# Fused units of a normalise, convolve and mix kernel: 88 of 96 from one fp32 product to three float32r products of two halves

**Profiler page.** How to read it: one execution, slowest core, us unless ns; L and a number is a source line. 1 busy time by engine, 2 the same in 40 slices (tenths; PEclk the granted TensorE clock), 3 DMA queues, 4 the chain that set the end, 5 groups by cost and what they waited for, 6 DMA issues and landing times.

```text
span 332.1 us, 6675 instructions; the slowest of 8 cores (328.5 to 332.1 us)
## 1 busy us (share of the span) xinstructions
PE 294.6 (89%) x2584; PEld 239.8 (72%) x2584; DVE 203.1 (61%) x410; ACT 193.4 (58%) x238; POOL 137.3 (41%) x87
## 2 busy tenths in 40 slices
PE   0125999999979889999999999999999999999992
PEld 0022555557967867986888988999888889889871
DVE  2768989999667166464568797722652552552563
ACT  1029948794587674880893983877948546031020
POOL 4030107875254717598327627537175335000000
PEclk9999999999999999999999999999999999999999
DMA  7999999699165893589689989895047744444446
GB/s 160 293 293 173 173 201 244 127 218 147 48 152 130 182 237 90 157 174 225 190 204 176 293 199 169 248 201 83 2 120 191 189 121 120 118 121 120 118 118 192
DMA packets 42544, 55.78 MB, mean 168 GB/s; under 512 B 4496, under 2 KB 40464, under 8 KB 42512
## 3 DMA queue, kind: packets, MB, share of 16 engines
q1 hardware_dynamic: 41264, 53.78, 72.6%
q10 hardware_dynamic: 1248, 1.57, 1.8%
HBM read 36.46 MB, written 18.87 MB: 167 GB/s over the span
## 4 chain that ended last, share of the span: by engine, by line
PE 70%; DMA 8%; ACT 6%; DVE 5%; POOL 5%; issue 3%; SPq 3%; DVEq 0%; ACTq 0%
PE conv L1232 41%; PE fus L1304 14%; PE conv L1258 12%; DMA xr<-in_x 4%; DMA rest<-in_x 3%; POOL z_lo L566 3%; PE fus L1258 2%; ACT z_f L640 2%; DMA out<-xr 1%; POOL zd L532 1%; ACT zx L649 1%; DVE xr L1015 1%; DVE a_stats L844 1%; ACT z_hi L691 1%; SPq L385 1%
## 5 line engine op out<-in xcount | busy, mean ns | idle before, releaser
L1232 PE MATMUL conv<-z_lo,w_hi 128*128 128x192 f16 (+1 forms) x660 | 163.2, 247 | 0.0
L1232 PE MATMUL conv<-z_hi,w_lo 128*128 128x192 f16 (+1 forms) x660 | 163.2, 247 | 0.0
L1232 PE MATMUL conv<-z_hi,w_hi 128*128 128x192 f16 (+1 forms) x660 | 163.1, 247 | 0.0
L709 ACT ACTIVATE xr<-y 32x384 f32<-32x384 f32 x92 | 50.6, 550 | 72.4 <-DVE y L993 70.1
L1304 PE MATMUL fus<-xr,wx 128*128 128x384 f32 x188 | 72.4, 497 | 5.9 <-DVE xr L1015 5.7
L1232 PEld LDWEIGHTS conv<-z_lo,w_hi 128*128 128x128 f16 x660 | 64.4, 98 | 12.2 <-issue 12.1
L1015 DVE SCALAR_TENSOR_TENSOR xr<-fus,bias,rest 128x384 f32<-128x384 f32 x94 | 56.6, 613 | 26.3 <-PE fus L1304 22.2
L1232 PEld LDWEIGHTS conv<-z_hi,w_hi 128*128 128x128 f16 x660 | 64.8, 98 | 7.2
L1232 PEld LDWEIGHTS conv<-z_hi,w_lo 128*128 128x128 f16 x660 | 64.4, 98 | 0.0
L640 ACT ACTIVATE z_f<-z_f,shf,scl 64x2112 f32<-64x2112 f32 (+2 forms) x28 | 46.3, 1667 | 0.3
L851 DVE BATCH_NORM_STATS2 x_stats<-xr 96x6 f32<-96x512 f32 x72 | 44.1, 673 | 2.9 <-DMA xr<-in_x 2.9
(11 more groups left out here) (139 smaller groups left out, 308.8 us busy)
## 6 DMA issues: line engine op xcount, KB each, us to landing
xr<-in_x SPq DMA_DIRECT2D x60, 288.0 KB, 8.9
out<-xr SPq DMA_DIRECT2D x44, 288.0 KB, 3.7
rest<-in_x SPq DMA_DIRECT2D x48, 96.0 KB, 2.9
out<-xr SPq DMA_DIRECT2D x44, 96.0 KB, 3.6
z_f<-in_x SPq DMA_DIRECT2D x28, 132.0 KB, 9.3
xr<-in_x SPq DMA_DIRECT2D x6, 384.0 KB, 10.8
att_in<-in_x SPq DMA_DIRECT2D x6, 384.0 KB, 10.5
xr<-in_wbase SPq DMA_DIRECT2D x1, 1024.0 KB, 13.5
```

Of the source, the lines that this page charges most:

```text
L709: last = nc.scalar.activation(dst, src, ACT.Copy)
L1232: ins = nc.tensor.matmul(dst[:, :, n0:n1], w, z, start=(first and i == 0 and n == 0), stop=(last and i == len(some) - 1 and n == 2))
```

**Timings so far.**

- time, median of 3: 333.81 us (333.35 to 334.43)
- span of the profiled execution (its slowest core): 332.1 us
- spans of the 8 cores: 328.5 to 332.1 us
- granted TensorE clock, mean of a core: 0.996 to 0.999
- PE, DVE, ACT, POOL busy: 294.6, 203.1, 193.4, 137.3 us
- fused products, PE (`fus<-xr,wx`, two records a unit): x188, 72.4 us
- evacuation of a unit, DVE (`xr<-fus,bias,rest`): x94, 613 ns each

**Computes.**

```python
# x: (16, 64, 192, 192) fp32
def _gn(v, G=32, eps=1e-5): ...          # group norm, two channels a group
def _forward(x, w1, b1, w2, b2, lk_filter, fusion_w, fusion_b):   # ATT = 16
    F_att, F_idt = (x[:, :ATT], x[:, ATT:])
    k = ...                               # 3x3 kernels per image from pooled F_att
    out_dk = ...                          # depthwise 3x3 of F_att with k
    out_lk = ...                          # 13x13 convolution of F_att, 16 to 16 channels
    out = jnp.concatenate([out_lk + out_dk, F_idt], axis=1)
    out = jnp.einsum('bchw,oc->bohw', out, fusion_w) + fusion_b[None, :, None, None]
    return out
x = x + _forward(_gn(x), ...)
```

**Patch.** For the 88 units ahead of the last stage's, ScalarE copies the unit's 384 columns to `x_hi` in float32r, VectorE subtracts that from the unit into `x_lo`, and TensorE multiplies `wx_hi x_hi`, `wx_lo x_hi` and `wx_hi x_lo` into one bank. Four halves' buffers go round. `ahead` sets the slot: ScalarE's copy two slots ahead of the product, VectorE's difference one slot ahead. `wx` is split in the same way once an image. To make room, `wab`, `vprod` and `lk_all` move into other buffers, so the first loads of `rest` wait for the third low part of the middle weights, and the clearing of `rest` moves into stage 2.

```diff
+SPLIT = NQ * (S - 1)
+HALVES = 4
+LEAD_HIGH, LEAD_LOW = 2, 1
...
+def ahead(lead):
+
+    slots = [(s, k) for s in range(2, S) for k in range(NK)]
+    at = {slot: [] for slot in slots}
+    for n, (s, k) in enumerate(slots):
+        for fs, u in fusions(s)[k]:
+            if NQ * fs + u < SPLIT:
+                first = 0 if fs < 1 else slots.index((fs + 1, 0))
+                at[slots[max(n - lead, min(n, first))]].append((fs, u))
+    return at
...
+        def unit_low(engine, eng, fs, at):
+
+            g = NQ * fs + at
+            eng.wait_ge(x_high, g + 1)
+            engine.tensor_tensor(x_lo[:, g % HALVES, :], unit_of(fs, at), x_hi[:, g % HALVES, :], ALU.subtract).then_inc(x_low, 1)
...
             load_raw(sp, 4)
+
+            sp.wait_ge(mids_low, 3)
             for i in range(2):
                 load_rest(i)
...
-            nc.gpsimd.memset(rest[0:XIDT, :, :], 0.0).then_inc(rest_cleared, 1)
...
+                if s == 2:
+                    pool.wait_ge(mids_low, 3)
+                    nc.gpsimd.memset(rest[0:XIDT, :, :], 0.0).then_inc(rest_cleared, 1)
...
+            def unit_high(fs, at):
+
+                g = NQ * fs + at
+                act.wait_ge(placed, 2 * fs + unit_at(fs, at) % 2 + 1)
+                if g >= HALVES:
+                    act.wait_ge(fuse_done, g - HALVES + 1)
+                nc.scalar.activation(x_hi[:, g % HALVES, :], unit_of(fs, at), ACT.Copy).then_inc(x_high, 1)
...
+            high_at = ahead(LEAD_HIGH)
             for s in range(2, S):
                 image, t = divmod(s, T)
-                after = fusions(s)
                 for k in range(NK):
...
+                    for unit in high_at[s, k]:
+                        unit_high(*unit)
...
+                                               op0=ALU.mult, op1=ALU.add).then_inc(wx_ready, 1)
+                dve.wait_ge(wx_ready, b + 1)
+                nc.vector.tensor_copy(wx_hi[:, b, :], wx[:, b, :]).then_inc(wx_high, 1)
+                dve.wait_ge(wx_high, b + 1)
+                nc.vector.tensor_tensor(wx_lo[:, b, :], wx[:, b, :], wx_hi[:, b, :], ALU.subtract).then_inc(x_mix, 1)
...
+            low_at = ahead(LEAD_LOW)
             for s in range(2, S):
                 image, t = divmod(s, T)
                 after = fusions(s)
                 for k in range(NK):
+                    for unit in low_at[s, k]:
+                        unit_low(nc.vector, dve, *unit)
...
+                if g >= SPLIT:
...
+                else:
+                    pe.wait_ge(x_high, g + 1)
                 before = bank_before(g)
                 if before is not None:
 
                     pe.wait_ge(out_ready, before + 1)
+                if g < SPLIT:
+                    top, low = x_hi[:, g % HALVES, :], x_lo[:, g % HALVES, :]
+                    nc.tensor.matmul(fused(g), wx_hi[:, image, :], top, start=True, stop=False)
+                    nc.tensor.matmul(fused(g), wx_lo[:, image, :], top, start=False, stop=False)
+                    pe.wait_ge(x_low, g + 1)
+                    nc.tensor.matmul(fused(g), wx_hi[:, image, :], low, start=False, stop=True).then_inc(fuse_done, 1)
+                    return
```

More of the change, by code:

```diff
@@ L23 @@
 F16 = mybir.dt.float16
+F32R = mybir.dt.float32r
 ALU = mybir.AluOpType
@@ L185, in build @@
         wf = sb("wf", [128, 3, 4, 256])
-        wab = sb("wab", [128, 3, 2, 256])
+        x_hi = sb("x_hi", [128, HALVES, HALF], F32R)
+        x_lo = sb("x_lo", [128, HALVES, HALF], F32R)
+        wx_hi = sb("wx_hi", [128, B, 128], F32R)
+        wx_lo = sb("wx_lo", [128, B, 128], F32R)
         raw_1 = att_in[:, :, :].rearrange("p k n -> p (k n)")[:, 0:ZI * ZC].rearrange("p (i n) -> p i n", i=ZI)
@@ L198, in build @@
         cst = sb("cst", [128, NCONST])
-        lk_all = sb("lk_all", [128, ATT * ATT * LK * LK // 128])
+        lk_all = y[:, :, :, :].rearrange("p q n e -> p (q n e)")[:, 0:ATT * ATT * LK * LK // 128]
         taps = sb("taps", [128, NTAP, NT], F16)
-        vprod = sb("vprod", [128, NTAP, NT])
         vtap = sb("vtap", [128, NTAP])
@@ L234, in build @@
         magdiag = sb("magdiag", [128, 2])
+        spare = (rest[:, :, :].rearrange("p k n -> p (k n)"), att_in[:, :, :].rearrange("p k n -> p (k n)"))
+        wab = [v[:, 0:3 * 2 * 256].rearrange("p (e b n) -> p e b n", e=3, b=2) for v in spare]
+        vprod = [v[:, 3 * 2 * 256:3 * 2 * 256 + NTAP * NT].rearrange("p (n t) -> p n t", t=NT) for v in spare]
         conv = ps("conv", [128, -(-NK // PAIR), 512])
@@ L317, in build @@
         placed_rest = sem("placed_rest")
+        wx_ready = sem("wx_ready")
+        wx_high = sem("wx_high")
+        x_high = sem("x_high")
+        x_low = sem("x_low")
         fuse_done = sem("fuse_done")
@@ L417, in wait_tiles, with unit_of @@
                 eng.wait_ge(x_loaded[m % R], load_count(m))
+        def unit_of(fs, at):
+            u = unit_at(fs, at)
+            return xr[:, load_of(TPS * fs + u // TA) % R, HALF * (u % TA):HALF * (u % TA) + HALF]
+        def unit_low(engine, eng, fs, at):
+            g = NQ * fs + at
+            eng.wait_ge(x_high, g + 1)
+            engine.tensor_tensor(x_lo[:, g % HALVES, :], unit_of(fs, at), x_hi[:, g % HALVES, :], ALU.subtract).then_inc(x_low, 1)
         def of_vector(s, g):
@@ L590, in mids_of @@
                 link(nc.gpsimd.tensor_tensor(wf[:, XS, 1:3, :], wf[:, XE, 1:3, :], wf[:, XO, 1:3, :], ALU.add), mids_ready)
-                link(nc.gpsimd.tensor_tensor(wab[:, :, :, :], wf[:, :, 0:4:2, :], wf[:, :, 1:4:2, :], ALU.add), mids_ready)
-            nc.gpsimd.memset(rest[0:XIDT, :, :], 0.0).then_inc(rest_cleared, 1)
+                link(nc.gpsimd.tensor_tensor(wab[b], wf[:, :, 0:4:2, :], wf[:, :, 1:4:2, :], ALU.add), mids_ready)
             nc.gpsimd.memset(zx[:, XS, :, :], 0.0).then_inc(z_cleared, 1)
@@ L606, in _ @@
             nc.gpsimd.tensor_tensor(eab, ef[:, :, 0:4:2, :], ef[:, :, 1:4:2, :], ALU.add).then_inc(edge_sums, 1)
-            link(nc.gpsimd.tensor_tensor(wab[:, :, :, :], wf[:, :, 0:4:2, :], wf[:, :, 1:4:2, :], ALU.add), mids_ready)
+            link(nc.gpsimd.tensor_tensor(wab[0], wf[:, :, 0:4:2, :], wf[:, :, 1:4:2, :], ALU.add), mids_ready)
             pool.wait_ge(pair_loaded, 16)
@@ L618, in _ @@
             act.dma_start(cst[:, 0:MIX], consts[:, 0:MIX]).then_inc(const_loaded, 16)
-            act.dma_start(lk_all[:, :], lkflat).then_inc(lk_loaded, 16)
+            act.dma_start(lk_all, lkflat).then_inc(lk_loaded, 16)
             load_raw(act, 0, (0,))
@@ L718, in mids_high_of @@
                 if j == JAB:
-                    scaled(w_hi[:, JAB, :, 0, :, :], wab[:, :, :, :], mids_high)
+                    scaled(w_hi[:, JAB, :, 0, :, :], wab[b], mids_high)
                 else:
@@ L897, in kernel_of @@
                     dve.wait_ge(taps_loaded, 16)
-                link(nc.vector.tensor_tensor(vprod[:, :, :], taps[:, :, :],
+                link(nc.vector.tensor_tensor(vprod[b], taps[:, :, :],
                                              kern[:, :].rearrange("p (o t) -> p o t", o=1).to_broadcast([128, NTAP, NT]), ALU.mult))
-                link(nc.vector.tensor_reduce(vtap[:, :], vprod[:, :, :], AX.X, ALU.add), kernel_spread)
+                link(nc.vector.tensor_reduce(vtap[:, :], vprod[b], AX.X, ALU.add), kernel_spread)
             def low_of(dst, high, src, done):
@@ L908, in mids_low_of @@
                 if j == JAB:
-                    low_of(w_lo[:, JAB, :, 0, :, :], w_hi[:, JAB, :, 0, :, :], wab[:, :, :, :], mids_low)
+                    low_of(w_lo[:, JAB, :, 0, :, :], w_hi[:, JAB, :, 0, :, :], wab[b], mids_low)
                 else:
@@ L935, in x_mix_of @@
                 nc.vector.scalar_tensor_tensor(out=wx[:, b, :], in0=c("fw"), scalar=x_rstd[:, 0:1], in1=c("eye"),
-                                               op0=ALU.mult, op1=ALU.add).then_inc(x_mix, 1)
+                                               op0=ALU.mult, op1=ALU.add).then_inc(wx_ready, 1)
[3 more added lines that the diff above has]
+                nc.vector.tensor_tensor(wx_lo[:, b, :], wx[:, b, :], wx_hi[:, b, :], ALU.subtract).then_inc(x_mix, 1)
             def x_bias_of(b):
@@ L1041, in _ @@
             dve.wait_ge(lk_loaded, 16)
-            link(nc.vector.tensor_reduce(mags[:, 0:1], lk_all[:, :], AX.X, ALU.max, apply_absolute_value=True), mags_ready)
+            link(nc.vector.tensor_reduce(mags[:, 0:1], lk_all, AX.X, ALU.max, apply_absolute_value=True), mags_ready)
             chunk_statistics(0, 4)
@@ L1292, in fuse @@
                     pe.wait_ge(post, 16)
[L1293 to L1299, removed]
+                if g >= SPLIT:
+                    if u % TA == 0:
+                        pe.wait_ge(x_loaded[n % R], load_count(n))
+                    if at < 2 or unit_at(fs, at - 1) % 2 != u % 2:
+                        pe.wait_ge(placed, 2 * fs + u % 2 + 1)
+                        if fs == S - 1:
+                            pe.wait_ge(placed_rest, u % 2 + 1)
+                else:
```

(1 more changed line is left out.)

**Effect.** The edit cost 14.2% of the run time.

The kernel after took 380.63 us (380.48 to 380.83) against 333.58 us (332.53 to 334.43) before: a ratio of 1.142 (95% interval 1.139 to 1.145), 47 us slower. The profiled execution's spans are 373.9 to 378.6 us, and its slowest core, 3, is shown. The prediction said 335 us, 324 to 350.

What follows compares the result with a forecast made beforehand. The prediction took TensorE alone to bound the chain from about 160 us, with ScalarE often on it before. From 333.8 us it took 9 saved on products, added 6 for order waits and 4 for early copies: 335 us, range 324 to 350.

Steps and rivals of the forecast that it cites:

- Three float32r products at the f16 rate: From about 160 us on: three products take 0.50 us against 0.66 a unit, saving at most 9 us over 56 units.
- Half that rate: From about 160 us on: float32r at half the f16 rate costs 18 us more, ending near 350 us; no separate chance.
- The chance on slower: Whole kernel: the probability given to a time slower than before, 0.49, against faster 0.40 and same 0.11.
- VectorE's differences: VectorE, 88 units: some 0.5 us each, 44 us; with ScalarE's copies, both engines nearly full in the 190 to 220 us window.
- The order of jobs: Six stages: ScalarE copies only after placing and share, VectorE's difference behind; 1 us of waiting each, 6 us.
- Copies ahead of 160 us: Before 160 us, ScalarE often on the chain: copies there also wait for one of four buffers, adding 4 us.

**Why it came out 47 us slower, and why the forecast of no more than some microseconds was wrong.**

The change: the last mixing runs in 96 units of 384 columns, and in 88 of them one fp32 product became three float32r products of two halves; ScalarE makes the high half by a copy, VectorE the low one by a difference, into one of four buffers. A stage is one of the twelve steps of 32 image rows; units are spread over stages 2 to 11. The prediction summed 333.8 - 9 + 6 + 4 to 335 us (324 to 350). Measured: 380.6 against 333.6 us.

**The main cause is VectorE's low half, and in it the second SBUF input.** The difference `xr - x_hi` reads two SBUF tensors while GpSimd's subtractions read SBUF. Of the 88, the 55 that met no GpSimd instruction took 0.55 us, none over 0.56, the 33 that met one took 1.55 us in the mean and up to 3.82. With a low part that reads one SBUF input (the high half is not subtracted), in the same place and behind the same waits, all took 0.53 to 0.55 us whether GpSimd worked or not, and the kernel took 353.1 instead of 380.6 us. That is 27.5 us of the 47, the later waits that follow from the long differences included. VectorE's evacuations of 384 columns, with one input in PSUM and one in SBUF, were not lengthened: none of the 23 that met GpSimd took over 0.61 us. The Trainium skill, "SBUF — State Buffer", section "Who interferes with whom", says that a VectorE instruction with two SBUF inputs contends with a GpSimd instruction that reads SBUF, under an exclusive lock held for the whole instruction. The trace agrees: a difference that began at 104.83 us, 0.4 us into a GpSimd subtraction, ended at 106.49, 0.43 us after that one's end at 106.06.

**The other low-part costs are some 10 us.** Without the low part at all the kernel took 342.6 us, in one run, against 353.1 with one SBUF input. In the kernel with one SBUF input VectorE still stood 41.9 us behind ScalarE's copies with the joins of the convolution queued behind it, and stage 2 still took 41.6 us, against 25.6 before the change.

**ScalarE's copies cost 8 to 13 us.** With all but the first four taken out of the changed kernel and the differences kept, the time fell by 13 us (to 367.3); taken out of the kernel without low parts, by 8 (from 342.6 to 334.7). With the first four copies moved ahead of stage 2 in both, it was 8.9 us (339.4 against 330.5).

**TensorE's own part is a small gain.** With both helpers gone and no late first copy the kernel took 330.5 against 333.0 us, ratio 0.992.

By stages, the forecast put 4 us more on what lies ahead of 160 us and 3 us less (9 saved, 6 lost) on the rest. Measured, stages 2 to 4 grew by 30.5 us and stages 5 to 11 by 16.7. The steps of the prediction, one by one:

- *Three float32r products at the f16 rate, 0.50 us a unit, 9 us saved where TensorE bounds.* The rate was right to a few hundredths: the records of a unit advance by 0.20, 0.18 and 0.18 us, 0.56 in all against 0.66. The unit saves 0.11 us, not 0.16, so the 56 units save 6 us, not 9. Half that rate, the only way to some 350 us that the prediction named, wasn't borne out. Its own sum for that way leaves out the 6 + 4 us of waits: 333.8 + 18 is 352, with them 362. The chance on slower, its largest, came true, but by a cost that it did not have in mind.
- *VectorE's differences take some 0.5 us each, 44 us, which brings VectorE near to full and has no term of its own in the sum.* This is the step that failed: the difference was mis-sized, and waiting for GpSimd had no term. The work alone takes 0.55 us; with the wait for GpSimd it is 0.92 us in the mean and 78.6 us in all, 30 more than 88 times 0.55. In stage 4 VectorE was busy 31.1 of 35.1 us, where it had been busy 14.9 of 26.9. The prediction names no row for its 0.5 us; the evacuations, at 613 ns for 384 columns, read one of their inputs from PSUM and say nothing of two in SBUF. The trace before held the warning: a low part of the weights with two SBUF inputs took 1.8 us twice and 3.4 us once, from 57.07 us, when GpSimd was in a sum that lasted until 58.83:

```profile
L903 DVE SCALAR_TENSOR_TENSOR w_lo<-xr,wscale,w_hi x3: 1806/1819/3377, 35.3 to 57.1; 128x1536 f16<-128x1536 f32 x3
```

```profile
55.38 3.45 POOL L607 TENSOR_TENSOR wab<-wf 128x1536 f32<-128x1536 f32 x1
```

- *The order of jobs costs 1 us in each of six late stages.* Wrong in place and size. Stages 9 and 10, with 12 units each, came out as long as before the change (25.4 and 25.2 against 25.3 us), and 1.3 us shorter with one SBUF input. The loss sits in stages 2, 4, 6 and 8: 44 us. With one SBUF input stage 4 fell from 35.1 to 25.6 us, below its 26.9 before the change; stages 6 and 8 kept 4.2 and 6.5 us of the 8.4 and 8.1 that they had lost. So in late stages there is a loss of this kind besides the second input, 10.7 us in two stages where 6 us in six were forecast. In 2 and 8 the 8 units share the last few slots (convolution products) of the stage, with a weight `wx` that has only just been made; that this crowding is what costs there is argued, not shown.
- *Copies ahead of 160 us, and their wait for one of four buffers, put 4 us on the chain.* The mechanism is seen, the size is far off: stage 2 alone grew by 19.7 us. ScalarE's first copy stands behind two normalisations and came at 102.0 us; VectorE stood 10.1 us for it with a join behind it, TensorE 9.3 us. Then copies waited for one of the four buffers 6.6 and 3.9 us, while products waited for evacuations queued behind the lengthened differences. Only 4 us of the 19.7 went with the second SBUF input. Without low parts and with the first four copies ahead of stage 2, that stage still took 31.3 us; without the later copies as well, 25.8.
- *The clock* had no term. TensorE stood from 93.3 to 102.6 us in stage 2; the granted clock was 0.5 (1.2 GHz) from 95 to 116 us, and float32r products advanced by 0.32 us instead of 0.18. It fell five times more, each time during or just after a stand of TensorE of 2.0 to 3.8 us, though not after every such stand, 48 us at 0.5 in all; with neither helper and early first copies its mean was 0.99. So it goes with the waits and deepens them. No run parts its share from theirs; an upper estimate comes from the trace: TensorE was busy 31 of those 48 us, and at twice the clock would have been for half, so at most some 16 of the 47 us. With one SBUF input it was 33 us at 0.5, 20 of them busy.

Left open: how much of the 10 us of the remaining low-part cost is VectorE's load and how much its standing behind ScalarE; what the lower clock is worth by itself; and whether a ring of more than four buffers would help.

**What to carry to other kernels.**

Before work is put on an engine that looks idle, ask where its inputs lie and who works beside it: an instruction of VectorE with two SBUF inputs next to a busy GpSimd is to be priced at its own time plus what is left of GpSimd's instruction (0.55 us became 1.55 in the mean here, and 3.82 at most), and the price shows as a longer duration, not as a wait. Look for the largest, not the mean, duration of such an instruction in the trace at hand. And a helper that stands ahead of a product in two in-order queues couples them: its first use, behind the longest jobs, costs more than its duration.

**What the runs showed of the hardware.**

- A float32r product of 384 columns advances TensorE by 0.17 to 0.20 us at a granted clock of 1.0 and by 0.32 us at 0.5. At the f16 rate of the trace before, 2.00 us for 24 products of 192 columns, it would be 0.17 us. Its weight load is recorded at 188 ns.
- The wait goes both ways: GpSimd's subtractions `zd`, 1613 ns in the mean before, took 1780 ns beside the differences, and one of 1.6 us took 1.92 at 106 us. With ScalarE's copies out and the differences kept it was 1779 ns; in every kernel whose low part has one SBUF input or is gone, 1617 to 1621 ns.
- With a reduction over a dimension of one, VectorE copies 384 columns in 0.53 to 0.55 us, also in the 42 of 88 cases in which a GpSimd instruction overlaps it.
